# Input transfers issued inside the first layer's program, and the attention's first looks on four banks with unread matmuls between looks

**Trace summary.** One profiled execution on the slowest core, in us unless ns is written; L12 is line 12 of the kernel. 1 busy time (PEld: TensorE's weight loads), 2 busy tenths in 40 slices (PEclk: granted clock), 3 DMA queues, 4 the chain that ended last, 5 costly groups with the idle time before them and its releaser, 6 DMA issues. The chain is left out here.

```text
span 2305.8 us, 25400 instructions
## 1 busy us (share of the span) xinstructions
PE 1940.7 (84%) x7578; PEld 1213.4 (53%) x7578; DVE 1407.1 (61%) x3603; ACT 1058.9 (46%) x2485; POOL 661.9 (29%) x1988
## 2 busy tenths in 40 slices
PE   2878777999858899889988988878899899889878
PEld 1445444555646568557655865533444444445434
DVE  3665765222359998999999899823335435334524
ACT  0432432111249998998899889710220220231121
POOL 2323323000034544554445444311110111011110
PEclk9787888999989999999999999977598689579668
DMA  6000000000100000000000000000000000000000
GB/s 229 1 0 0 0 0 0 0 0 0 55 0 1 1 1 1 1 1 1 1 1 1 1 1 1 1 0 0 1 1 10 1 1 0 10 1 0 10 1 9
DMA packets 6442, 19.89 MB, mean 9 GB/s; under 512 B 942, under 2 KB 3694, under 8 KB 5039
## 3 DMA queue, kind: packets, MB, share of 16 engines
q1 hardware_dynamic: 6318, 18.43, 2.2%
HBM read 16.33 MB, written 2.10 MB: 8 GB/s over the span
## 5 line engine op out<-in xcount | busy, mean ns | idle before, releaser
L1275 ACT ACTIVATE mem_arena<-mem_arena,r_shift 128x256 f32<-128x256 f32 x864 | 385.1, 510 | 28.4 <-POOL r_shift L1214 28.3
L1045 DVE BATCH_NORM_STATS2 r_moments<-mem_arena 128x6 f32<-128x512 f32 x576 | 379.8, 690 | 20.9 <-ACT mem_arena L1275 18.3
L1786 ACT ACTIVATE e_PT<-e_banks 128x2048 f32<-128x2048 f32 (+1 forms) x48 | 76.5, 1593 | 354.9 <-PE e_banks L1910 354.9
L1354 PE MATMUL r_bank<-G,r_wT 128*128 128x256 f32 x1024 | 227.6, 380 | 6.8 <-ACT mem_arena L1275 5.9
L1364 PE MATMUL r_bank<-G,ident 128*128 128x512 f32 x384 | 217.4, 650 | 15.0 <-ACT r_wT L1301 14.0
L1543 DVE CUSTOM_DVE_ANT_0 e_seen<-e_banks,mask_q 128x512 f32<-128x512 f32 (+3 forms) x256 | 115.0, 488 | 176.1 <-PE e_banks L1889 175.5
L1354 PEld LDWEIGHTS r_bank<-G,r_wT 128*128 128x128 f32 x1024 | 191.5, 190 | 36.0 <-issue 10.5
L1889 PE MATMUL e_banks<-e_KT,e_QT 32*128 32x384 f32 (+3 forms) x512 | 186.7, 711 | 25.8 <-DVE e_NM L1543 22.7
L1022 DVE MAX8 r_top<-r_bank 128x8 f32<-128x256 f32 x384 | 147.4, 408 | 28.2 <-PE r_bank L1354 27.8
L1889 PEld LDWEIGHTS e_banks<-e_KT,e_QT 32*128 32x128 f32 x512 | 87.2, 284 | 125.3 <-DVE e_NM L1543 88.1
L1371 PEld LDWEIGHTS r_bank<-ident,mem_arena 128*128 128x128 f32 x576 | 72.3, 150 | 151.3 <-DVE mem_arena L1061 116.3
(11 more groups left out here) (296 smaller groups left out, 3557.3 us busy)
## 6 DMA issues: line engine op xcount, KB each, us to landing
w<-in_w SPq DMA_DIRECT2D x3, 1024.0 KB, 14.3
X<-in_x SPq DMA_DIRECT2D x1, 2048.0 KB, 8.5
out_x<-X SPq DMA_DIRECT2D x4, 512.0 KB, 3.0
w_in<-in_w_in SPq DMA_DIRECT2D x1, 1156.0 KB, 9.2
mem_arena<-in_wq SPq DMA_DIRECT2D x1, 1024.0 KB, 17.2
mem_arena<-in_wo SPq DMA_DIRECT2D x1, 1024.0 KB, 20.8
gate<-in_gate SPq DMA_DIRECT2D x1, 1024.0 KB, 4.8
up<-in_up SPq DMA_DIRECT2D x1, 1024.0 KB, 6.9
```

The lines of the kernel that those rows point to most:

```text
L1045: last = dve.bn_stats(moments[:, a.lane, 2 * p:2 * p + 2, :].rearrange("p two c -> p (two c)"), u[a.lane][:, 2 * p:2 * p + 2, :].rearrange ...
L1275: last = act.activation(u[a.lane][:, h, :], u[a.lane][:, h, :] if k else scores[:, h, :], ACT.Relu, bias=shift[:, a.lane, h:h + 1])
L1354: last = pe.matmul(scores[:, h, :], lhs, (G1 if a.first else G2)[:, h, i, :], start=i == 0, stop=i == 1)
L1786: act.activation(PT[w][:], banks[:, WAVE:WAVE + 4, 0:width], ACT.Exp).then_inc(R["pt"], 1)
```

**Timings so far.**

| what | value |
|---|---|
| median of 3 runs | 2315.86 us |
| profiled execution, its own time | 2307.6 us |
| its span | 2305.8 us |
| TensorE busy, granted clock over the span | 1940.7 us (84%), 0.864 |
| VectorE, ScalarE, GpSimd busy | 1407.1, 1058.9, 661.9 us |
| X, 2048 KB, issue to landing | 8.5 us |
| w_in, 1156 KB, issue to landing | 9.2 us |
| w_out, 512 KB, issue to landing | 10.3 us |
| had, the last of the feed-forward weights, issue to landing | 16.0 us |

**Task.**

```python
x = x + _layernorm(_L0_attn_ref(_layernorm(x), ...))   # SSM: in-projection, causal conv, scan, gate, out-projection
x = x + _layernorm(_L0_ffn_ref(_layernorm(x), ...))    # silu(x W1) * (x W3), Hadamard transform, W2
x = x + _layernorm(_L1_attn_ref(_layernorm(x), ...))   # three entmax-1.5 steps over a memory of 256 rows
x = x + _layernorm(_L1_ffn_ref(_layernorm(x), ...))    # below; x is 4 x 512 x 256, float32

# the attention inside _L1_ffn_ref: 16 heads of 16, causal, 4 sequences of 512
k = concat([k_p, k_r], -1)                              # k_r, q_r rotated
q = concat([q_p, q_r], -1)
scores = einsum('bqhd,bkhd->bhqk', q, k) / sqrt(16)
scores = where(causal, scores, finfo.min)
probs = softmax(scores, -1)
out = einsum('bhqk,bkhd->bqhd', probs, v) @ o_w
# then a router over 7 experts (top 2) and a shared one, each silu(x wg) * (x wu) @ wd
```

**Modification.** SyncE's transfers move from `load_block` into the SSM program, so that its engines run while the transfers are issued. X is split: the first sequence goes first, the other three behind `w_in` and `w_out`. `LOAD_SSM` is split into the small constants and the two weights, and each engine waits only for what it uses. GpSimd's transform of W2 now also waits until VectorE has written the first normalised rows. In the attention, the looks of group 0 use four banks instead of two. `keep_clock` issues matmuls of `ident` (128x128) with `cos_t` (128x512) into the bank that the next look overwrites; nobody reads them: two ahead of looks 0, 4 and 8 of group 0, and one ahead of every even look of the other groups.

```diff
--- before.py
+++ after.py
@@ -70,21 +70,9 @@
 ...
 
-def load_block(nc, T, dram):
+def load_block(nc, T):
 
     with nc.Block() as block:
-        @block.sync
-        def _(sp):
-            sp.dma_start(T["X"][:], dram["x"]).then_inc(T["s_x"], 16)
-            for name in LOAD_SSM:
-                sp.dma_start(T[name][:], dram[name]).then_inc(T["s_ssm"], 16)
-            for name in LOAD_FFN:
-                sp.dma_start(T[name][:], dram[name]).then_inc(T["s_ffn"], 16)
-            for name in LOAD_MEM:
-                sp.dma_start(T[name], dram[name]).then_inc(T["s_mem"], 16)
-            for name in LOAD_MOE:
-                sp.dma_start(T[name][:], dram[name]).then_inc(T["s_moe"], 16)
-
         @block.gpsimd
         def _(pool):
             pool.memset(T["half_neg"][:], -0.5)
@@ -102,7 +90,7 @@
 ...
 
-def ssm_block(nc, T):
+def ssm_block(nc, T, dram):
 ...
 
@@ -194,14 +182,27 @@
 
             return ap.unsqueeze(2).to_broadcast([ap.shape[0], NH0, P])
 
+        @block.sync
+        def _(sp):
+            sp.dma_start(X[:, 0:TPB, :], dram["x"][:, 0:TPB, :]).then_inc(T["s_x"], 16)
+            for name in LOAD_SMALL:
+                sp.dma_start(T[name][:], dram[name]).then_inc(T["s_small"], 16)
+            for name in LOAD_SSM:
+                sp.dma_start(T[name][:], dram[name]).then_inc(T["s_ssm"], 16)
+            sp.dma_start(X[:, TPB:, :], dram["x"][:, TPB:, :]).then_inc(T["s_xs"], 16)
+            for name in LOAD_FFN:
+                sp.dma_start(T[name][:], dram[name]).then_inc(T["s_ffn"], 16)
+            for name in LOAD_MEM:
+                sp.dma_start(T[name], dram[name]).then_inc(T["s_mem"], 16)
+            for name in LOAD_MOE:
+                sp.dma_start(T[name][:], dram[name]).then_inc(T["s_moe"], 16)
+
         @block.vector
         def _(dve):
             dve.memset(conv_in[:, :, 0:DCONV - 1], 0.0)
-            dve.wait_ge(T["s_x"], 16)
-            dve.wait_ge(T["s_ssm"], 16 * len(LOAD_SSM))
-            dve.wait_ge(a_ready, 1)
-            dve.tensor_scalar(neg_a[:], neg_a[:], -1.0, None, ALU.mult)
+
             def row_stats(b):
+                dve.wait_ge(T["s_x"] if isinstance(b, int) and b == 0 else T["s_xs"], 16)
                 for t in range(TPB):
                     dve.bn_stats(stats[:, t, :], X[:, b * TPB + t, :])
                 dve.drain()
@@ -341,6 +342,9 @@
 
             row_stats(0)
             normed_rows(0)
+            dve.wait_ge(T["s_small"], 16 * len(LOAD_SMALL))
+            dve.wait_ge(a_ready, 1)
+            dve.tensor_scalar(neg_a[:], neg_a[:], -1.0, None, ALU.mult)
             steps_and_conv(0)
             with dve.Fori(0, B - 1) as b:
                 chunks(b, True)
@@ -349,7 +353,6 @@
         @block.gpsimd
         def _(pool):
             skip_h = col("skip")
-            pool.wait_ge(T["s_ssm"], 16 * len(LOAD_SSM))
             def row_rstd(b):
                 pool.wait_ge(mv_ready, at(b, 1, 1))
                 pool.tensor_tensor(var_eps[:], mv[:, :, 1], T["eps"][:, 0:TPB], ALU.add)
@@ -403,7 +406,9 @@
 
             row_rstd(0)
 
+            pool.wait_ge(T["s_small"], 16 * len(LOAD_SMALL))
             pool.wait_ge(T["s_ffn"], 16 * len(LOAD_FFN))
+            pool.wait_ge(xn_ready, 1)
             src, to, span = T["w2"], T["fly"], 1
             while span < HT:
                 a = src[:].rearrange("p (g two h) d -> p g two (h d)", two=2, h=span)
@@ -418,7 +423,7 @@
 
         @block.scalar
         def _(act):
-            act.wait_ge(T["s_ssm"], 16 * len(LOAD_SSM))
+            act.wait_ge(T["s_small"], 16 * len(LOAD_SMALL))
             act.activation(neg_a[:], col("A_log"), ACT.Exp).then_inc(a_ready, 1)
             def columns(b):
                 act.wait_ge(xnT_in_psum, at(b, 1, 1))
@@ -490,7 +495,8 @@
 
         @block.tensor
         def _(pe):
-            pe.wait_ge(T["s_ssm"], 16 * len(LOAD_SSM))
+            pe.wait_ge(T["s_small"], 16 * len(LOAD_SMALL))
+
             def columns(b):
                 pe.wait_ge(xn_ready, at(b, 1, 1))
                 for k in range(KD):
@@ -602,6 +608,7 @@
 
             last_reader = {2: xt_ready, 3: cb_ready, 5: state_ready, 7: x_ready}
             columns(0)
+            pe.wait_ge(T["s_ssm"], 16 * len(LOAD_SSM))
             projections(0, True)
             with pe.Fori(0, B - 1) as b:
                 chunks(b, True)
@@ -1453,7 +1460,7 @@
         V = sb("e_V", [P, TPB, NHA, SLOT])
 
         NM = sb("e_NM", [P, TPB, 4, SLOT])
-        seen = sb("e_seen", [P, 2, S])
+        seen = sb("e_seen", [P, 4, S])
 
         QA = sb("e_QA", [P, 2, S])
         PT = [sb(f"e_PT{w}", [P, 4, S if w < 2 else 2 * P]) for w in range(NW)]
@@ -1485,6 +1492,10 @@
 
             return (TPB - kb) * P
 
+        def look_bank(g, n):
+
+            return LOOK + n % (2 if g else 4)
+
         def turns(eng, front, body):
 
             front(0)
@@ -1540,7 +1551,7 @@
                 j = n % 4
                 for i, c0 in LOOKS[n // 4]:
                     width = (i + 1) * P
-                    last = dve.tensor_tensor_reduce(out=seen[:, n % 2, c0:c0 + width], in0=bank[LOOK + n % 2][:, c0:c0 + width],
+                    last = dve.tensor_tensor_reduce(out=seen[:, n % 4, c0:c0 + width], in0=bank[look_bank(g, n)][:, c0:c0 + width],
                                                     in1=T["mask_q"][:, S - width:], scale=-1.0, scalar=-MASKED,
                                                     op0=ALU.add, op1=ALU.min, accum_out=NM[:, i, j, HDA:HA])
                 last.then_inc(R["max"], 1)
@@ -1879,14 +1890,23 @@
                     last = pe.matmul(bank[7], q_rot[:, gs], qdT[:], start=True, stop=True)
                 last.then_inc(R["b_done"], 1)
 
+            def keep_clock(o, count):
+
+                for _ in range(count):
+                    pe.matmul(o, ident[:], cos_t[:], start=True, stop=True)
+
             def look(b, g, n):
 
                 j = n % 4
                 hp = slice(SLOT * j, SLOT * (j + 1))
-                if n >= 2 or g:
+                if g:
                     pe.wait_ge(R["max"], at(b, NG * NL, g * NL + n - 1))
+                elif n >= 4:
+                    pe.wait_ge(R["max"], at(b, NG * NL, n - 3))
+                if n % (2 if g else 4) == 0:
+                    keep_clock(bank[look_bank(g, n)], 1 if g else 2)
                 for i, c0 in LOOKS[n // 4]:
-                    last = pe.matmul(bank[LOOK + n % 2][:, c0:c0 + (i + 1) * P], QT[hp, g, i * P:(i + 1) * P],
+                    last = pe.matmul(bank[look_bank(g, n)][:, c0:c0 + (i + 1) * P], QT[hp, g, i * P:(i + 1) * P],
                                      KT[hp, g, 0:(i + 1) * P], start=True, stop=True)
                 last.then_inc(R["look"], 1)
 
@@ -2049,7 +2069,8 @@
             turns(pe, front, body)
 ...
-LOAD_SSM = ("vec", "ident", "tri", "w_in", "w_out")
+LOAD_SMALL = ("vec", "ident", "tri")
+LOAD_SSM = ("w_in", "w_out")
 LOAD_FFN = ("w1", "w3", "w2", "had")
 LOAD_MEM = ("memory", "wq", "wk", "wv", "wo")
 LOAD_MOE = ("kvq_d", "k_pe", "q_pe", "q_rot", "rk_pe", "rk_rot", "cos_t", "sin_t", "v_u", "o_w",
@@ -2065,7 +2086,7 @@
             T[name] = ctx.enter_context(nc.sbuf_tensor(name, list(shapes[name]), F32))
 
     with ExitStack() as keep:
-        for name in ("s_x", "s_ssm", "s_ffn", "s_mem", "s_moe", "s_exp", "s_out"):
+        for name in ("s_x", "s_xs", "s_small", "s_ssm", "s_ffn", "s_mem", "s_moe", "s_exp", "s_out"):
             T[name] = keep.enter_context(nc.semaphore(name))
         T["X"] = keep.enter_context(nc.sbuf_tensor("X", [P, TILES, D], F32))
         for name in ("half_neg", "eps", "eps_ssm"):
@@ -2079,9 +2100,9 @@
         with ExitStack() as layer0:
             place(layer0, ("w_in", "w_out") + LOAD_FFN)
             T["fly"] = layer0.enter_context(nc.sbuf_tensor("fly", [P, HT, D], F32))
-            load_block(nc, T, dram)
+            load_block(nc, T)
             if upto >= 1:
-                done = ssm_block(nc, T)
+                done = ssm_block(nc, T, dram)
             if upto >= 2:
                 ffn_block(nc, T)
         place(keep, LOAD_EXP)

```

**Estimate beforehand.** It took the start to be bound by SyncE's issue of transfers until 27.84 us and the attention by a slowly clocked TensorE. 2315.9 - 29 (start) - 15 (looks) + 5 (later turns) = 2277 us, range 2248 to 2306.

**Effect.** New time over old: 0.9743, so faster.

The changed kernel takes 2256.71 us, the median of 4 runs (2249.27 to 2261.89), against 2315.96 us (2310.85 to 2320.22) for the kernel before beside it. The ratio is 0.9743, with a 95% interval of 0.9708 to 0.9777: 59 us less, 2.6%. The profiled execution took 2261.89 us, 45.7 us less than the profiled one of before. The two lie closer together than the medians do: the profiled execution of before is 8.4 us under the median of that kernel, that of the changed kernel 5.2 us over its own. So the two traces can account for 45.7 of the 59 us.

The account below looks back on a forecast made before the run.

Parts of the forecast that it names:

- The start: First layer: transfers inside the SSM program put the first projection near 14 us, 32 us earlier; net 29 us less.
- its debt: First layer: 3 us given back, since GpSimd's transform of W2 now falls on the step sizes and the convolution.
- Group 0's looks: Last layer's attention: four banks and a full clock take 15.8 us to about 12 per sequence, 15 us in all.
- The step that failed: Attention: unread matmuls and clock counted only in group 0's looks (15 us less) and later turns (5 us lost).
- The later groups: Attention, twelve turns: six unread matmuls each, about even at a clock of 0.9; 5 us lost over the twelve.
- An unread matmul: Attention, TensorE: about 0.88 us at full clock; six make 5.3 us in a turn, twelve turns 64 us.
- A turn at full clock: Attention, later groups: TensorE about 13 us, plus 5.3 of unread matmuls, plus 2.6 idle: 21 us against 22.9.
- The strongest way to the slower side: Attention turns: clock stays low, unread matmuls cost 1.5 us, each turn loses about 9 us; near 2380 us; slower: 0.12.

**Why the time fell, and where the prediction was right and wrong.**

The kernel became 59 us faster (ratio 0.9743), where 2277 us, 39 less, was forecast. There are two main causes. The first is that the first layer's engines no longer wait until every input transfer is issued: with the new start alone the kernel took 0.9893 of the time before, 20 us less by the medians and 25 by the ratio. The second is in the last layer's attention, four banks for group 0's looks together with unread full-array matmuls ahead of them: about 30 us (2285.1 us with the start alone, 2275.9 with four banks as well, 2254.8 with the unread matmuls ahead of group 0's looks as well, all on one chip). The last of these stands 50 us below the kernel before (2305.2 us there), a ratio of 0.9783; the 9 us from there to 0.9743 are within the intervals. The unread matmuls of the other three groups changed nothing that could be measured (2258.6 us without, 2260.9 with, in a pair of kernels that differ in nothing else).

The traces say how far single executions bear this out. For group 0's looks, the turns and the stretches behind them together, one trace each:

| last layer, from group 0's looks on | traces, us |
|---|---|
| two banks, no unread matmuls | 728.5, 736.5 |
| four banks, no unread matmuls | 716.6 |
| four banks, unread matmuls ahead of group 0's looks | 695.6, 704.8 |
| the same and ahead of the later groups' looks | 710.6, 699.6 |

The same attention code differs by 8 to 11 us from trace to trace. Within that, the banks and group 0's unread matmuls took 16 us each off the layer, and the later groups' nothing.

**The start was forecast rightly, its debt too small.** The forecast was a first projection near 14 us and 3 us given back, 29 us in all. It stood at 13.25 us, but 8.2 us were given back by the scan's first transposes: GpSimd's transform of W2, which had lengthened four normalisations from 1.38 to 9.60 us, now lengthened the convolution from 14.4 to 25.8 us, of which 3.2 us were hidden. The trace shows how. VectorE's convolution steps in the changed kernel, 23.9 to 40 us, nanoseconds minimum/median/maximum:

```profile
L258 DVE SCALAR_TENSOR_TENSOR m_conv<-m_conv_in,vec,m_conv x7: 752/2679/2839, 23.2 to 37.8; 128x512 f32<-128x512 f32 x7
```

and the first three of GpSimd's six operations beside them:

```profile
23.78 2.37 POOL L416 TENSOR_TENSOR fly<-w 128x1024 f32<-128x1024 f32 x1 [15.31 <-DMA had<-in_had]
26.10 2.81 POOL L417 TENSOR_TENSOR fly<-w 128x1024 f32<-128x1024 f32 x1
29.05 2.61 POOL L416 TENSOR_TENSOR w<-fly 128x1024 f32<-128x1024 f32 x1
```

The first of the seven steps began ahead of the transform and took 0.75 us; the other six stand beside the six GpSimd operations, at a median of 2.68 us: one VectorE step gets through for each operation of GpSimd. The Trainium skill (SBUF — State Buffer, "SBUF: two separate sides") says that the two engines share a pair of ports as an exclusive lock, which a VectorE operation with two SBUF inputs also needs, and that the loser waits for the whole instruction; the trace agrees, one step for one operation. It says too that a transfer cannot slow a compute operation. That agrees as well: with the transform moved to the end of the layer, and the transfers still beside them, the steps took 13.9 us of work again, 3.90 and 9.97. Moving the debt did not save it. At the end of the layer TensorE was idle 16.4 us ahead of its first use of the transformed weights instead of 3.1, which is 13.3 us lost for 8.6 us won, and the kernel took 2260.9 us (a ratio of 0.9786 against 0.9743, with intervals that overlap).

How much of the start's gain reaches the last layer is less sure than its 25 us look. Five kernels have this very start (the changed one, the start alone, and three that differ from the changed one only in the attention), and their first look stands at 1549.6 to 1560.8 us, against 1577.3 before: 17 to 28 us earlier. The parts of the new start (the moved transfers, the split X, the separate waits) were not run one by one.

**Group 0's looks: the size right, the reason half wrong.** The forecast was 15.8 us down to about 12 in each sequence, 15 us in all; the traces have 63.2 and 49.0 us, 14.2 less, and in three of the four sequences 11.8 us at a clock of 1.00. But it was put down to the banks and the clock together, and it is the banks' alone: with four banks and no unread matmuls the looks took 39.5 us. The unread matmuls make them longer, by 9.4 us over four sequences; the higher clock does not pay for them there.

**The step that failed is what the unread matmuls buy.** The prediction looked for their gain beside them: inside group 0's looks, and in the later turns that hold them. It gave nothing to what comes after them. With unread matmuls ahead of group 0's looks alone, the turn that follows runs at a clock of 1.00 and takes 15.3 us, where it took 22.6 at 0.50 without any (sequence 1; over the four sequences 14.7 to 20.1 us against 18.2 to 22.6, 65.4 against 84.1 in all). In the changed kernel itself the gain shows behind the later turns. The stretches from the last maxima to the next sequence's looks take 378.4 us instead of 389.3, 10.9 less, a term that the forecast had at nothing. Their first 10 us run at a clock of 0.66 to 1.00, where it was 0.50 to 0.53 before. All eight traces of this document bear it out: 378.3 and 378.4 us in the two kernels with full-array unread matmuls in the later groups, 386.2 to 389.5 in the six without them.

So the trace of the changed kernel, 45.7 us shorter than that of before, against the 39 us forecast: 24.7 us at the scan instead of 29, looks 14.2 instead of 15, turns 7.2 us longer instead of 5, the stretches behind them 10.9 us shorter instead of unchanged, and 3 us elsewhere. The forecast of 2277 us was 20 us too high. The traces show 7 of them; the other 13.5 are the distance of the two profiled executions from their medians, which no trace here explains. That the forecast came no further off owes something to errors that cancel: the start and the turns gave 4 and 2 us less than it had, the stretches behind 11 us more.

**The later groups: forecast as about even, and so they are.** An unread matmul was put at 0.88 us at full clock, and measures that: a first turn at full clock has TensorE busy for 17.10 us with six of them (in the trace with the transform last) and for 11.82 without. A turn at full clock was put at 21 us; it took 21.2 with TensorE busy 18.34. The clock was expected at 0.9 and was 0.65 in three of the twelve turns, 0.92 to 1.00 in the others. The 5 us of loss forecast stand against 7.2 in the two traces, less than the 8.7 us by which the turns of two traces with the same code differ. Together with the stretches behind, which gain, the kernels with and without them are 0.1% apart.

**The strongest way to the slower side**, a clock that stays low while the unread matmuls are paid for, was a true danger: with as many matmuls on a quarter of the array the kernel took 2406.9 us (ratio 1.0434), near the 2380 us that was given for it. TensorE was busy 93% of a turn there (32.45 of 34.90 us) and the clock 0.50. The Trainium skill (TensorE: Matmul & The Clock Gate, "What's actually happening") says that a gate sets the clock by how busy the array has been recently. The traces agree in part: the turn busy for 32.45 of 34.90 us stayed at 0.50, and the same turn of the changed kernel, busy for 18.34 of 21.20 us, ran at 1.00. The two kernels differ only in how much of the array the unread matmuls use.

**Left open.** Why the first turn with unread matmuls ran at 0.65 and took 29 us in three sequences of the profiled execution and at 0.92, 21.6 us, in the remaining one: with the transform moved, the same attention code had it at 1.00 and 20.0 us in one sequence, at 0.92 in another and at 0.65 in two, and no run here takes it apart. It costs up to 9 us a sequence, so the six unread matmuls of that turn may be worth leaving out; they were not tried without those of the other two turns. The four banks' gain in time (9 us, with intervals that overlap) is smaller than what they take from the looks (23 us); the turns behind them were 5 us longer in that trace, the stretches behind those 2 us shorter, and its first look stood 9 us later than with the start alone, with the same code ahead of it. Two banks with unread matmuls were not tried, so the share of the banks in the 30 us is known only without them.

**What to carry to other kernels.**

Transfers issued in a program of their own held back every engine here until the last one was issued, at 27.84 us: put them into the first program that computes, in the order of use, and give each reader its own semaphore. Where TensorE works in 32-row or 32-column pieces and shows half its clock while busy, a few full-array matmuls just ahead of a dense stretch can pay, because what comes after them runs faster (15.3 us instead of 22.6); test a small number first, since six in each later turn brought nothing, and the same number on 32 rows made the kernel 4% slower than before the change. And a GpSimd operation with two inputs on the side is not free when it is moved: it delayed the VectorE operations beside it in both places, and at a third place TensorE waited for it, so count its debt at the new place.

**What was not expected of the hardware.**

A TensorE that was busy 93% of a turn (32.45 of 34.90 us) stayed at a clock of 0.50 where nearly all its matmuls used 32 rows or 32 columns, while the same turn with its six unread matmuls on the full array ran at 1.00 (18.34 of 21.20 us). It did not do so everywhere: three first turns with six of them stood at 0.65. What the unread matmuls gave came after them and outlasted them, by a whole turn of 15.3 us in one case. Four looks on different rows and different banks end together in 1.14 us, as long as two took (1.13 us). And VectorE's and GpSimd's operations on SBUF went in turns, one for one, at 2.68 us a step instead of 0.75.
